# First-layer expert matrices kept on the chip and copied per block by GpSimd, in place of a transfer per block, in a decoder layer with a mixture of experts

## The diff under test

The first-layer matrices of all 8 experts (2 MB) are loaded once, in the routing stage, into a buffer of 16 KB a partition. In the expert stage the per-block transfer is gone. Instead GpSimd reads the block's expert number and copies that expert's matrix from the large buffer into one of the same two working buffers; in its turn j it does so for block j+2, before it scatters the results of block j. TensorE waits for the copy where it waited for the transfer. The core of it:

```diff
@@ -938,7 +938,7 @@
     sb = lambda n, s, d=fp32: ctx.enter_context(nc.sbuf_tensor(n, s, d))
     sem = lambda n: ctx.enter_context(nc.semaphore(n))
     i32 = mybir.dt.int32
-    w2, b1, b2, moe_in = shared
+    w1, w2, b1, b2, moe_in = shared
     block_expert, block_row = counts_tab
     region = tables["region"]
     pad = sb("pad", [128, PADS, BLK // 128, ROW])
@@ -965,6 +965,7 @@
         def _(sp):
 
             sp.dma_start(w2[:], t["L0_xattn_e_w2"].rearrange("e (c p) d -> p e c d", p=128)).then_inc(moe_in, 16)
+            sp.dma_start(w1[:], t["L0_xattn_e_w1"].rearrange("e d f -> d e f")).then_inc(moe_in, 16)
             sp.dma_start(b1[:], t["L0_xattn_e_b1"].rearrange("e (c p) -> p e c", p=128),
                          allow_slow_non_contiguous=True).then_inc(moe_in, 16)
             sp.dma_start(b2[:], t["L0_xattn_e_b2"].partition_broadcast(128)).then_inc(moe_in, 16)
@@ -1073,7 +1074,7 @@
     block_expert, block_row = counts_tab
     two = lambda n, s, d=fp32: [sb(f"{n}{i}", s, d) for i in range(2)]
     w1 = two("w1_", [D, FF])
-    w2, b1, b2, moe_in = shared
+    w1_all, w2, b1, b2, moe_in = shared
     ident = tables["ident"]
     xr = two("x_rows", [128, BLK // 128, ROW])
     xt = two("x_t", [D, BLK])
@@ -1083,7 +1084,7 @@
     where = [sb(f"where{r}", [128, BLK // 128], i32) for r in range(4)]
     share = [sb(f"share{r}", [128, BLK // 128]) for r in range(4)]
     passed = sem("e_passed")
-    w1_in = [sem(f"w1_in{i}") for i in range(2)]
+    w1_copied = sem("w1_copied")
     x_in = [sem(f"rows_in{i}") for i in range(2)]
     x_turned, x_copied, up_done, gelu_done, down_done, res_done, where_done, share_done, plain_done = (sem(f"e_{n}") for n in (
         "x_turned", "x_copied", "up_done", "gelu_done", "down_done", "res_done", "where_done", "share_done", "plain_done"))
@@ -1132,15 +1133,12 @@
         def _(sp):
             def body(n, r):
                 j, i = 4 * n + r, r % 2
-                e = expert_of(sp, j)
                 at = sp.value_load(block_row[0:1, bass.ds(j, 1)], min_val=0, max_val=NULL_ROW + (SPARE - 1) * BLK)
 
                 wait(sp, x_turned, j - 1)
                 wait(sp, where_done, j - 1)
                 wait(sp, share_done, j - 1)
                 sp.dma_start(xr[i][:], rows_dram[bass.ds(at, BLK)].rearrange("(a p) r -> p a r", p=128)).then_inc(x_in[i], 16)
-                wait(sp, up_done, FC * (j - 1))
-                sp.dma_start(w1[i][:], t["L0_xattn_e_w1"][bass.ds(e, 1)].rearrange("a d f -> d (a f)")).then_inc(w1_in[i], 16)
 
             turns(sp, body)
             sp.dma_start(g_rows[:], t["L0_xattn_ln3_g"].partition_broadcast(128)).then_inc(c_in, 16)
@@ -1159,7 +1157,7 @@
 
         @block.tensor
         def _(pe):
-            pe.wait_ge(moe_in, 48)
+            pe.wait_ge(moe_in, 64)
 
             def turn(n, r):
                 j, i = 4 * n + r, r % 2
@@ -1171,7 +1169,7 @@
 
             def up(n, r):
                 j, i = 4 * n + r, r % 2
-                pe.wait_ge(w1_in[i], 16 * (2 * n + r // 2 + 1))
+                pe.wait_ge(w1_copied, j + 1)
                 pe.wait_ge(x_copied, j + 1)
                 for c in range(FC):
                     if c % 2 == 0:
@@ -1213,7 +1211,7 @@
 
         @block.scalar
         def _(act):
-            act.wait_ge(moe_in, 48)
+            act.wait_ge(moe_in, 64)
 
             def body(n, r):
                 j, i = 4 * n + r, r % 2
@@ -1266,7 +1264,7 @@
                     copy_x(*follower(*follower(n, r)))
                 finish(n, r)
 
-            dve.wait_ge(moe_in, 48)
+            dve.wait_ge(moe_in, 64)
             copy_x(0, 0)
             copy_x(0, 1)
             turns(dve, body)
@@ -1308,8 +1306,16 @@
 
         @block.gpsimd
         def _(pool):
+            def copy_w1(n, r):
+                j, i = 4 * n + r, r % 2
+                e = expert_of(pool, j)
+                wait_apart(pool, up_done, FC * (j - 1), passed)
+                nc.gpsimd.tensor_copy(w1[i][:], w1_all[:, bass.ds(e, 1), :].rearrange("p a f -> p (a f)")).then_inc(w1_copied, 1)
+
             def body(n, r):
                 j = 4 * n + r
+                if not (is_last(n, r) or is_last(*follower(n, r))):
+                    copy_w1(*follower(*follower(n, r)))
                 wait_apart(pool, res_done, j + 1, passed)
                 wait_apart(pool, where_done, j + 1, passed)
                 for a in range(NT2):
@@ -1317,6 +1323,9 @@
                                                  res[r][:, a, :], None).then_inc(placed[r], 16)
 
             nc.gpsimd.memset(mh[:], -0.5).then_inc(mh_done, 1)
+            pool.wait_ge(moe_in, 64)
+            copy_w1(0, 0)
+            copy_w1(0, 1)
             turns(pool, body)
             pool.wait_ge(mh_done, 1)
             pool.wait_ge(c_in, 32)
@@ -1360,7 +1369,7 @@
                               second_rows, early_slot, sem)
         with ExitStack() as moe:
             sb = lambda n, s: moe.enter_context(nc.sbuf_tensor(n, s, fp32))
-            shared = (sb("w2_all", [128, E_, FC, D]), sb("b1_all", [128, E_, FC]), sb("b2_all", [128, E_, D]),
+            shared = (sb("w1_all", [D, E_, FF]), sb("w2_all", [128, E_, FC, D]), sb("b1_all", [128, E_, FC]), sb("b2_all", [128, E_, D]),
                       moe.enter_context(nc.semaphore("moe_in")))
             with ExitStack() as part:
                 routing(nc, part, t, x2_all, tables, rows_dram, banks[0:4], shared, constants, counts_early, early, spent)
```

## The computation

```python
def _moe(x, rw, rb, w1, b1, w2, b2):
    xf = x.reshape(T, D)
    router_weights = jax.nn.softmax(xf @ rw + rb, axis=-1)
    topw, topi = jax.lax.top_k(router_weights, K)             # K = 2
    topw = jax.nn.softmax(topw, axis=-1)
    combine = jnp.zeros((T, E), xf.dtype).at[jnp.arange(T)[:, None], topi].add(topw)
    h = jax.nn.gelu(jnp.einsum('td,edf->etf', xf, w1) + b1[:, None, :], approximate=False)   # 128 -> 512
    eo = jnp.einsum('etf,efd->etd', h, w2) + b2[:, None, :]                                  # 512 -> 128
    out = jnp.einsum('etd,te->td', eo, combine)
    return out.reshape(x.shape)

x = _layernorm(x + _attn(x, x, x, ..., True), ln1_g, ln1_b)
x = _layernorm(x + _attn(x, encoder_output, encoder_output, ..., False), ln2_g, ln2_b)
x = _layernorm(x + _moe(x, router_w, router_b, e_w1, e_b1, e_w2, e_b2), ln3_g, ln3_b)
```

## Where the time went without the edit

| | |
|---|---|
| time, median of 3 runs | 816.01 us (815.54 to 817.13) |
| the profiled execution | 813.92 us, its span 811.9 us |
| routing stage, DMA engines busy near full share | 560 to 590 us |
| routing stage, GpSimd's last scatter ends | 605.5 us |
| expert stage, 610 to 770 us | PE busy 149.6 of 160 us, granted clock 0.96 |
| the same stretch, GpSimd busy | 74.8 us |
| 39 transfers of an expert's first matrix | 256 KB each, 2.6 us from issue to landing |
| expert stage, TensorE waits for rows | 47.8 us in 3 waits, the longest, 46.0, before the stage's first block |
| SyncE, reading one expert's number (L1136) | 0.6 us |

### Its profile

The page is one execution under the profiler, slowest core; times in us unless marked ns, Lnnn a source line. Parts: engine busy times, 40 slices in busy tenths (PEclk is TensorE's granted clock), DMA queues, the critical chain, the costliest instruction groups (busy, mean ns, idle before and its releaser), DMA issues. The chain is left out here.

```text
span 811.9 us, 21219 instructions
## 1 busy us (share of the span) xinstructions
PE 598.5 (74%) x7350; PEld 461.4 (57%) x7403; DVE 493.9 (61%) x1298; ACT 300.6 (37%) x595; POOL 356.6 (44%) x421
## 2 busy tenths in 40 slices
PE   2677679879779779679779896672006999999782
PEld 0445457657557557557557774452005999999630
DVE  5545586787787687797787879844401444444355
ACT  2050354445344345344345446131003444444223
POOL 6060351451451351451451541876761455555545
PEclk9997899999999899999999999695557999999986
DMA  3625653563562553553662404215913454554262
GB/s 117 106 91 98 162 142 71 128 149 83 111 152 79 112 142 82 118 149 79 113 150 74 104 17 133 61 49 124 177 54 103 139 140 138 139 144 140 78 227 84
DMA packets 127370, 92.54 MB, mean 114 GB/s; under 512 B 25688, under 2 KB 116824, under 8 KB 127288
## 3 DMA queue, kind: packets, MB, share of 16 engines
q1 hardware_dynamic: 122744, 81.95, 42.4%
q0 software_dynamic: 4544, 9.38, 3.7%
HBM read 52.27 MB, written 38.24 MB: 111 GB/s over the span
## 5 line engine op out<-in xcount | busy, mean ns | idle before, releaser
L700 ACT ACTIVATE probs<-bank 128x512 f32<-128x512 f32 (+1 forms) x256 | 150.5, 595 | 187.9 <-PE bank L582 185.9
L890 POOL TENSOR_SCALAR_AFFINE_SELECT probs<-probs 128x512 f32<-128x512 f32 x128 | 80.0, 636 | 136.0 <-ACT probs L700 135.7
L776 DVE TENSOR_REDUCE row_max_self<-bank 128x4 f32<-128x512 f32 x128 | 86.6, 687 | 76.0 <-PE bank L564 75.3
L1316 POOL DMA_INDIRECT result_dram<-result,where x78 | 74.7, 958 | 83.6 <-DVE result L1261 59.8
L1225 ACT ACTIVATE hidden<-bank,b_all 128x256 f32<-128x256 f32 x156 | 64.8, 470 | 76.7 <-PE bank L1179 76.0
L776 DVE TENSOR_REDUCE row_max_cross<-bank 128x4 f32<-128x480 f32 x128 | 80.7, 651 | 19.2 <-PE bank L564 17.6
L564 PE MATMUL bank<-k_pack_self,q_diag_self 96*128 96x128 bf16 x512 | 55.7, 237 | 32.7 <-DMA q_diag_self<-q_dram 28.1
L1189 PEld LDWEIGHTS bank<-w_all,hidden 128*128 128x128 f32 x624 | 75.6, 192 | 2.0
L1189 PE MATMUL bank<-w_all,hidden 128*128 x624 | 75.8, 275 | 0.0
L1179 PE MATMUL bank<-x_t,w 128*128 128x256 f32 x312 | 75.7, 387 | 0.0
L621 PE MATMUL bank<-probs,head_ones 128*32 128x128 f32 (+1 forms) x2048 | 70.7, 280 | 0.0
(11 more groups left out here) (261 smaller groups left out, 1048.7 us busy)
## 6 DMA issues: line engine op xcount, KB each, us to landing
w<-in_L_xattn_e_w SPq DMA_DIRECT2D x39, 256.0 KB, 2.6
k_pack_self<-k_dram SPq DMA_DIRECT2D x16, 384.0 KB, 5.2
q_diag_self<-q_dram SPq DMA_DIRECT2D x32, 192.0 KB, 6.3
q_diag_cross<-q_dram SPq DMA_DIRECT2D x32, 192.0 KB, 5.7
k_pack_cross<-k_dram SPq DMA_DIRECT2D x16, 360.0 KB, 5.0
x_rows<-rows_dram SPq DMA_DIRECT2D x39, 130.0 KB
q_dram<-q_parts_self SPq DMA_DIRECT2D x16, 256.0 KB, 2.5
q_dram<-q_parts_cross SPq DMA_DIRECT2D x16, 256.0 KB, 2.5
```

Of the source, the lines that this page charges most:

```text
L700: nc.scalar.activation(probs[0:keys, b % 2, 4 * u:4 * u + 4].rearrange("p h q -> p (h q)"), t_bank[u % 2][0:keys, :], ACT.Exp, scale=SCORE ...
L776: nc.vector.tensor_reduce(row_max[k_][:, b_, 4 * u:4 * u + 4], n_bank[u % 2][:, 0:4 * keys].rearrange("p (h k) -> p h k", h=4), AX.X, ALU. ...
L890: nc.gpsimd.affine_select(out=p, in_=p, compare_op=ALU.is_ge, fill=0.0, base=0, pattern=[[0, 4], [1, SQ]], channel_multiplier=-1).then_inc ...
L1316: nc.gpsimd.indirect_dma_start(result_dram, bass.IndirectOffsetOnAxis(ap=where[r][:, a:a + 1], axis=0), res[r][:, a, :], None).then_inc(pl ...
```

## Forecast, written ahead of the run

A loop through GpSimd's copy and scatters over two blocks was to bound the expert stage at 4.7 us a turn against 3.73: 0.97 us in about 37 turns, 36 us, less 3 at the start, 33; 849 us, 836 to 864 eight times in ten.

## On the chip

Change in run time: +3.0%.

The changed kernel takes 840.21 us (median; 837.05 to 840.81) against 815.77 us before, 24.4 us more; the ratio is 1.0295, interval 1.026 to 1.033. The profiled execution took 839.91 us with a span of 838.2.

The account below looks back on a forecast made before the run.

Parts of the forecast that it names:

- TensorE's pace before, and the transfer that ends no wait: Expert stage, 39 turns: TensorE sets the pace at 3.73 us; removing the matrix transfer frees almost nothing in steady turns.
- The loop over two blocks: Expert stage: GpSimd's copy for block j+3 stands behind block j's scatters, closing a loop of 9.5 us, 4.75 a block.
- The sizes in the loop: Reading 0.5 us, copy 0.8, hand-over 0.1, products 3.68, to result 1.31, to scatter 0.89, scatters 2.22; together 9.5 us.
- The number of turns: Expert stage: about 37 turns, each charged 0.97 us more, 36 us in all.
- The start: Start of the expert stage: TensorE's wait for rows, about 1.8 us, and SyncE's shorter queue; 3 us taken off.
- The load costs nothing: Routing stage: the one large load falls there, its end is set by GpSimd's scatters; counted as nothing.
- The other side: Expert stage: GpSimd copies in 1.5 us of idle time, TensorE never waits, 813 us; faster by over 0.2% given 5%.

## Looking back

### Why the prediction was right in its cause and too high in its size

The prediction said 849 us, between 836 and 864; the kernel took 840.2. It lies in the range, and the added time was 24.4 us in place of the 33 that were forecast. The range was set somewhat wider than its own terms: with the copy at 0.64 us and the reading hidden the sum gives about 838, with the copy at 1.2 about 858.

**Main cause.** The kernel became slower because TensorE now waits for GpSimd's copy: its turn in the expert stage went from 3.73 to 4.49 us. GpSimd works its queue in order, and the copy for block j+3 stands behind the scatters of block j. TensorE needs this copy for its first product of j+3, which it runs ahead of the second product of j+2, and the scatters of j+2 need that second product. (Here the first product is that of a block's rows with its expert's first matrix, the second that with the second matrix, and the scatters write the block's results.) So two turns can't be shorter than one way round this loop: in the changed kernel's trace copy 0.62, hand-over 0.13, both products 3.78, on to the last result 1.31, to the first scatter 0.89, both scatters 2.23, together 8.96 us; the turns measured 8.98 for two, 4.49 each, against 3.73 before. Shown by three runs: with the copy made one turn earlier, and as many copies, the kernel took 814.3 us, 0.9963 of before; with the copy behind the scatters of its own turn, so that the loop spans one block, it took 1072.5 us (one execution, partly by a lower TensorE clock); with a second copy of 0.62 us in each turn it took 851.2 us, 11.0 more than with one copy, nearly half the length of the 39 added copies (24.3 us) and not all of it.

The loop is in the chain of the changed kernel that ended last (start us, us, what), and one way round it reads as follows, from copy to copy:

```profile
663.42 0.63 POOL w L1313
...
664.17 1.99 PE bank L1177 x8
666.16 1.80 PE bank L1187 x16
...
668.09 0.44 DVE plain L1254
...
668.98 0.17 DVE result L1259
...
670.15 0.27 POOL result_dram L1322
...
670.45 0.29 POOLq L1115
...
670.77 0.15 POOLq L1115
...
671.43 0.95 POOL result_dram L1322
672.38 0.63 POOL w L1313
```

**TensorE's pace before, and the transfer that ends no wait: right.** The prediction took TensorE to set the pace and the transfers per block to hold up nothing in the steady turns. TensorE was busy for 100 of 100 us of steady turns; without the transfers, but with the copies out of the way, the kernel was at 0.9963 of before (0.9923 to 1.0004), and its steady turns stayed at 3.73, so removing the 39 transfers gave nothing there.

**The loop over two blocks: right,** as above, in its members and in the number of blocks.

**The sizes in the loop: the step that missed.** The loop was put at 9.5 us, 4.7 a turn after some hiding; it is 8.96. Reading the expert's number was priced at 0.5 us in line; the chain has it (POOLq L1115, 0.29 and 0.15 us, at 670.45) between the start of the first scatter and the second, since GpSimd's queue reads registers ahead while a scatter runs, and the copy follows the last scatter at once. So its price is nothing. The copy, put at 0.8 between 0.64 and 1.26, is 0.62: like the pass with one input of the same shape in the kernel before, 0.636. The products took 3.78 in place of 3.68, by the distances in the trace. With 8.96 in the prediction's own sum, 0.75 us in 37 turns less 3, the added time comes to 24.8 us, beside 24.4 measured. That it comes so close is partly luck, since the two misses that follow go opposite ways.

**The number of turns: too high.** 37 turns were charged with the whole difference. The trace of the changed kernel shows why it is fewer: the copies for blocks 0, 1 and 2 end by 621.4 us, before the first scatter of results starts at 626.07; TensorE waits for a copy for the first time at block 3, 0.38 us at 629.02; and the third to the sixth turn cost 0.3 us each. With the 24.6 us of the 32 turns after them that is 25.9 us, or 34 turns of 0.76, 1.9 us less than 37 of 0.75.

**The start: nearly right.** 3 us were taken off. From the stage's first GpSimd instruction to the first product it became 1.7 us shorter, 4.6 in place of 6.3, since SyncE reads and issues less ahead of the second row load: TensorE starts to turn the rows of the first two blocks 1.1 us apart in place of 2.3. Up to the first product of block 2 the gain is 2.3 us, 12.08 in place of 14.35.

**The load costs nothing: right.** The one load of all first matrices was counted as free, hidden in the routing stage. With the load alone added to the kernel before, it took 815.9 us, 0.9985 of before (0.9952 to 1.0018).

**The other side.** The strongest case against was that GpSimd might use its 1.5 us of idle time in each turn for the copy, so that TensorE never waits. That time exists, but it lies before the scatters whose results TensorE has yet to make, and the copy that is needed next comes behind those of the block before; idle time on an engine that works in order helps only work that stands ahead of what it waits for. With the copy made one turn earlier TensorE indeed never waited for it in the steady turns, and the kernel took 814.3 us, where 813 was given for this side.

### What to carry to other kernels

When work is moved to an engine that already has a place in the turn, follow the loop: from the new instruction to whoever needs it, on to what that lets the same engine do, and back; divide its length by the number of blocks it spans and compare with the turn. Here the engine was idle for over 40% of the time and the copy was 0.62 us, and yet it cost 25 us; moved one turn further ahead it cost nothing. Busy shares don't show this, and where such a loop sets the pace, the price of an instruction in it is its length over the blocks spanned (here 0.55 us over two blocks, 0.29 us a turn measured).

### What the runs showed of the hardware

**GpSimd holds up some of VectorE's instructions.** In the kernel with the copy one turn earlier, the two scalings of the results (L1259) took 1.21 us from 677.77, 1.33 from 681.50; alone they take 0.48. They end at 678.98 and 682.83, 0.09 us after GpSimd's copy ends (678.89, 682.74), having stood through the rest of a scatter (to 678.27, 682.12) and the whole copy. By their duration over the run (ns, min/median/max), that kernel first, the changed kernel second:

```profile
L1259 DVE TENSOR_SCALAR result<-plain,share x78: 273/602/791, 625.3 to 765.1; 128x128 f32<-128x128 f32 x78
```

```profile
L1259 DVE TENSOR_SCALAR result<-plain,share x78: 273/285/621, 625.3 to 791.3; 128x128 f32<-128x128 f32 x78
```

By the Trainium skill, "SBUF — State Buffer", section "Who interferes with whom", a VectorE instruction in a two-port mode and a GpSimd instruction exclude one another for a whole instruction. The trace agrees: the held instructions end within 0.1 us of GpSimd's. It can be seen in the kernel before too, where the small copy L1248 took 0.42 us from 661.33 to 661.75, where a scatter ended (661.77), and 0.17 us where no scatter ran. VectorE's busy time in 100 us of turns rises from 42.4 (before) to 57.2 us, and TensorE, busy for all of the 100 us, does not wait for it. What it would cost in a kernel bound by VectorE, no run here shows.

**The clock.** With about 5 us of idle time in each turn TensorE's granted clock was 0.78 in the mean, and in the turn shown the first product took 3.77 us at 0.50, the lower of the two levels (1.2 GHz), after 4.98 us of idle time. In the steady turns of the changed kernel and of the one with two copies, where TensorE waited at most 1.2 us for a copy, it stayed at 1.00, 2.4 GHz. The kernel with the copy behind its scatters came out 62 us above what the loop at full clock was forecast to give, 1010 us at most. The Trainium skill, "TensorE: Matmul & The Clock Gate", Part 1, says that the throttled state is the default and that activity releases it; these windows agree, with 0.78 beside the long wait in each turn and 1.00 beside the short ones.

What is open: the 2 us by which the kernel with the earlier copy lies below the one before are within its interval, so by the times alone it is not settled whether the shorter start is worth anything. In the traces, one execution each, the stretch from the expert stage's first GpSimd instruction to its last scatter of results is 155.9 us in that kernel and 158.4 in the one before (158.9 with the load alone), nearly all of it gained before the first product of block 2.
